# Attention stage of an attention and mixture-of-experts kernel: small matmul jobs moved to other slots and another PSUM bank

**Profile.** The page is one execution under the profiler, slowest core; times in us unless marked ns, Lnnn a source line. Parts: engine busy times, 40 slices in busy tenths (PEclk is TensorE's granted clock), DMA queues, the critical chain, the costliest instruction groups (busy, mean ns, idle before and its releaser), DMA issues. The chain is left out here.

```text
span 1263.2 us, 20824 instructions
## 1 busy us (share of the span) xinstructions
PE 1192.0 (94%) x5372; PEld 650.9 (52%) x5373; DVE 698.9 (55%) x1243; ACT 494.2 (39%) x922; POOL 782.8 (62%) x526
## 2 busy tenths in 40 slices
PE   5999999999999999999969999699999999999995
PEld 2445545555545555544439999444444444444442
DVE  4776776776776776776427644144444433433332
ACT  1456666666666666666633222011111111111110
POOL 1487887887887887888860377335555544454443
PEclk7799999999999999999979999799999999999998
DMA  6567668667668668667326985534454555556651
GB/s 187 141 168 213 185 179 214 185 179 210 182 181 214 180 177 218 184 180 190 130 109 228 373 314 169 172 94 144 145 167 150 170 168 181 193 176 195 193 204 49
DMA packets 116747, 230.26 MB, mean 182 GB/s; under 512 B 19230, under 2 KB 22046, under 8 KB 116704
## 3 DMA queue, kind: packets, MB, share of 16 engines
q1 hardware_dynamic: 85216, 160.35, 43.0%
q0 software_dynamic: 23936, 54.72, 14.3%
q10 hardware_dynamic: 7552, 14.68, 3.4%
HBM read 150.14 MB, written 98.39 MB: 197 GB/s over the span
## 5 line engine op out<-in xcount | busy, mean ns | idle before, releaser
L762 DVE TENSOR_REDUCE row_max<-bank 128x1 f32<-128x512 f32 x512 | 342.3, 686 | 165.1 <-PE bank L582 164.2
L695 ACT ACTIVATE probsT<-bank 128x512 f32<-128x512 f32 x512 | 299.8, 596 | 204.1 <-PE bank L594 200.8
L451 POOL TENSOR_TENSOR key_sum<-key_sum,probsT 128x1024 f32<-128x1024 f32 x128 | 300.2, 2376 | 0.1
L582 PE MATMUL bank<-k_stack,q_stack 96*128 96x512 f32 x512 | 278.3, 547 | 14.9 <-DMA q_stack<-q_hi 6.6
L1506 PE MATMUL bank<-gate_up_sb,rows_T 128*128 x576 | 273.3, 597 | 1.6 <-ACT rows_T L1453 1.6
L447 POOL TENSOR_TENSOR key_sum<-probsT 128x1024 f32<-128x1024 f32 x64 | 151.5, 2378 | 114.8 <-ACT probsT L695 114.8
L594 PE MATMUL bank<-q_stack,k_stack 99*128 99x512 f32 x512 | 207.4, 406 | 1.7 <-ACT probsT L695 1.5
L1371 POOL DMA_INDIRECT out<-rows_final,slot_info x72 | 73.1, 1015 | 189.1 <-DVE rows_final L1429 158.7
L582 PEld LDWEIGHTS bank<-k_stack,q_stack 96*128 96x128 f32 x512 | 98.1, 192 | 178.4 <-DVE row_max L762 138.6
L1460 ACT ACTIVATE gated<-bank 128x256 f32<-128x256 f32 x72 | 27.7, 384 | 361.9 <-PE bank L1506 361.9
L1506 PEld LDWEIGHTS bank<-gate_up_sb,rows_T 128*128 128x128 f32 x576 | 104.7, 192 | 106.5 <-issue 106.5
(11 more groups left out here) (139 smaller groups left out, 1368.6 us busy)
## 6 DMA issues: line engine op xcount, KB each, us to landing
expert_rows_dram<-zero_rows SPq DMA_DIRECT2D x16, 1152.0 KB, 7.2
expert_rows_dram<-rows_out SPq DMA_DIRECT2D x72, 256.0 KB, 2.5
k_stack<-hi_dram SPq DMA_DIRECT2D x60, 256.0 KB, 6.6
q_stack<-hi_dram SPq DMA_DIRECT2D x60, 256.0 KB, 7.1
x_row<-in_x SPq DMA_DIRECT2D x16, 512.0 KB, 3.8
rows_ext_dram<-hid SPq DMA_DIRECT2D x16, 512.0 KB, 5.7
hidT_dram<-hidT SPq DMA_DIRECT2D x16, 512.0 KB, 2.9
tok<-hidT_dram SPq DMA_DIRECT2D x16, 512.0 KB, 6.1
```

Of the source, the lines that this page charges most:

```text
L451: nc.gpsimd.tensor_tensor(total, total, probs(k), ALU.add).then_inc(added, 1)
L582: nc.tensor.matmul(logit_bank[i % 2][:, :], q_stack[par][g][0:K_LOGIT, h, q * P:(q + 1) * P], k_stack[par][g][0:K_LOGIT, h, :], start=True ...
L695: nc.scalar.activation(probsT[:, j, :], key_bank[j % 2][:, :], ACT.Exp, scale=SCALE).then_inc(probs_ready, 1)
L762: nc.vector.tensor_reduce(row_max[g][:, i:i + 1], logit_bank[i % 2][:, :], AX.X, ALU.max)\
```

**Old kernel.**

| what | value |
| --- | --- |
| time, median of 3 runs | 1268.74 us (1265.4 to 1270.77) |
| the profiled execution's own time | 1265.4 us |
| its span in the profile | 1263.2 us |
| TensorE busy over the span | 1192.0 us (94%) |
| VectorE, ScalarE, GpSimd busy | 698.9 (55%), 494.2 (39%), 782.8 us (62%) |
| stretch 320 to 360 us: TensorE, VectorE, ScalarE, GpSimd busy | 39.84, 28.55, 24.73, 32.20 us |
| granted TensorE clock in that stretch | 1.00 |
| reductions of logits tiles (`row_max`) | 512, mean 686 ns |
| exponentials (`probsT`) | 512, mean 596 ns |

**Reference program.**

```python
# x: (16, 256, 512), cond: (16, 512) of 0 and 1
def cond_ref(x, mask, Wq, Wo):          # 8 heads, dk = 32
    xt = jnp.transpose(x, (0, 2, 1))
    q = xt @ Wq.T
    qh = q.reshape(B, T, NH, dk).transpose(0, 2, 1, 3)
    scores = scale * jnp.einsum('bhqd,bhkd->bhqk', qh, qh)
    logits = (scores * cmask + (1.0 - cmask) * NEG) * rmask
    attn = jax.nn.softmax(logits, axis=-1)
    ctx = jnp.einsum('bhqk,bhkd->bhqd', attn, qh)
    out = ctx.transpose(0, 2, 1, 3).reshape(B, T, D) @ Wo.T
    return jnp.transpose(out, (0, 2, 1))

def ffn_ref(h):                         # shared expert + 8 experts, top 2 by router
    ...
x = x + ffn_ref(cond_ref(x, cond, Wq, Wo))
```

**Change tried.**

`prev_hid1` starts in slot 16 instead of 15. `v0` goes from slot 16 to slot 19 and is copied out there, no longer in slot 17. `prev_router` goes from misc bank 1 to misc bank 0, where its predecessor is `max0`. VectorE issues `lower_max` one slot earlier (after the reduction of slot 11 of a group) and `normalise` one slot earlier (after that of slot 12).

```diff
--- before.py
+++ after.py
@@ -42,10 +42,10 @@
 
 MISC = [("v1", (2, 3), 0), ("proj1", (4, 7), 1), ("prev_sums1", (9,), 0), ("prev_hid0", (10, 14), 1),
         ("max1", (11,), 0),
-        ("prev_hid1", (15, 18), 0), ("v0", (16,), 1), ("proj0", (20, 22), 1), ("prev_hidT0", (23,), 0),
-        ("sums0", (25,), 0), ("prev_hidT1", (26,), 1), ("max0", (27,), 0), ("prev_router", (28, 30, 31), 1)]
+        ("prev_hid1", (16, 18), 0), ("v0", (19,), 1), ("proj0", (20, 22), 1), ("prev_hidT0", (23,), 0),
+        ("sums0", (25,), 0), ("prev_hidT1", (26,), 1), ("max0", (27,), 0), ("prev_router", (28, 30, 31), 0)]
 MASKED_AT = {"proj1": 8, "proj0": 23}
-EMPTIED_AT = {"proj1": 8, "v0": 17, "proj0": 24}
+EMPTIED_AT = {"proj1": 8, "proj0": 24}
 
 MISC_SETUP = [("wqT", 0), ("p0", 1), ("p1", 0), ("first_v0", 1), ("woT", 0), ("p2", 1), ("first_max0", 0)]
 MISC_TAIL = [("tail_sums1", 0), ("tail_hid0", 1), ("tail_hid1", 0), ("tail_hidT0", 0), ("tail_hidT1", 1),
@@ -814,10 +814,10 @@
                         turn_sums(sums, c)
                     if j == 10:
                         invert(sums, c, 2 * bs + gs)
-                if j == 12 and maxi in names:
+                if j == 11 and maxi in names:
                     b1, _, g1 = place(b, 0, g, 1)
                     lower_max(b1, g1, maxi, misc_count(b, kind, maxi))
-                if j == 13 and sums in names:
+                if j == 12 and sums in names:
                     if g == 1 and kind != FIRST:
                         dve.wait_ge(written[BANK_OF["prev_hid1"]], misc_count(b, kind, "prev_hid1") + 1)
                     normalise(bs, gs)
```

**Forecast.** TensorE was taken to set the attention stage's pace. Two new waits, about 10 and 9.5 us, were summed as 19; slack may return a quarter, leaving plus 15 us: 1284 us, range 1271 to 1292.

**After the run.** New time over old: 1.0096, so slower.

The changed kernel takes 1279.33 us (median of 4 runs, 1278.2 to 1279.71) against 1268.28 us for the kernel before in the same measurement: 11 us more, ratio 1.0096 with a 95% interval of 1.0078 to 1.0115.

The account below looks back on a forecast made before the run.

Parts of the forecast that it names:

- Router behind max0: Slot 28: router's first part in bank 0 must follow max_lo, delaying the next logits load 0.6 to 0.7 us, fifteen times, about 9.5 us.
- v0 in slot 19, proj0 in 20: Slot 20: TensorE waits about 0.7 us to load proj0 until ScalarE copies v0 out; fourteen rows, about 10 us.
- The earlier VectorE jobs: Attention stage: the earlier normalise brings nothing, since the projection it feeds did not wait; no term for the earlier lower_max.
- The allowance for slack: Attention stage: later slack, such as occasional waits for stack loads, may return a quarter of the 19 us.
- The strongest way to the other side: Slots 15 to 18: hidden TensorE gaps; more evenly spread heavy slots return 1 us a row, queues absorb both waits: about 1260 us.

**Why the prediction was right, and where a step of it failed.**

The forecast was 1284 us, slower by 15 us, within 1271 to 1292; measured were 1279.33 us, slower by 11.05.

**The main cause.** Two small jobs were put directly behind the job whose PSUM bank they reuse: the router behind the transposed row maxima (max0), and a part of the query projection (proj0) behind the transposed values (v0). TensorE, which sets the pace of the attention, then waits for another engine to empty the bank. A slot is one of the 32 steps of a batch row. In each row the slot with the router's first part grew from 1.27 to 1.91 us and the slot with proj0's first part from 1.34 to 1.97 us. With the router alone put back into its old bank the kernel took 1269.67 us and its attention stage 8.45 us less than in the changed kernel; with v0 and the second half of the output projection alone put back it took 1271.39 us and 8.44 us less. The two add up to 16.9 us. The kernel before with only the two VectorE jobs moved, which has neither stall, has 17.0 us less attention than the changed kernel.

**Router behind max0: right.** The prediction said 0.6 to 0.7 us a row, from the end of VectorE's reduction and the length of `max_lo`, the VectorE job that empties the bank of the maxima; measured were 0.64. It counted fifteen rows. The trace has 14 such waits, since the last row computes no max0 for a next row: 8.45 us where 9.5 were put down. The stall would probably be longer without the earlier `max_lo` of the same change: in the kernel before it ran at 339.16 us, 1.24 behind the start of the router at 337.92. What the router's new bank costs without that move no run shows.

**v0 in slot 19, proj0 in 20: right in mechanism, a little too large.** The prediction read ScalarE's queue as three jobs of 0.6 us, the copy of the output projection (hid), an exponential and the copy of v0, and expected TensorE to wait 0.7 us. The three took 1.57 us and not 1.8, as each began before the record of the one ahead had ended. The slot took 0.63 us more, 8.44 us in all where 10 were put down. Moving v0's transposes is free by itself (0.43 us less in their old slots, 0.44 more in the new one). With v0 left in its new slot and only proj0 started one slot later the kernel took 1273.44 us, 5.9 us less than the changed one: most of the cost is the missing distance between the two jobs, not the slot of v0. The load of proj0 still came 0.14 us behind the end of the copy there, so that a small rest of the wait stayed. By the Trainium skill, page "PSUM — Partial Sum Buffer", section "Engine vs sequencer instructions", ScalarE's and VectorE's queues are strictly first in, first out and matmuls start and complete in program order. The trace agrees: the v0 copy ran at 295.57, behind the hid copy of 294.60 and the exponential of 295.10, and the next logits, which do not need that copy, were loaded at 296.85, behind proj0, although TensorE had loaded nothing in the 0.81 us before 296.31.

**The earlier VectorE jobs: the step that failed.** The prediction looked at `normalise` (the softmax division of the context) alone, found nobody waiting for it, and wrote that the move brings nothing. For the earlier `lower_max`, which writes `max_lo`, it put down nothing and gave no reason. That job releases SyncE, which waits for it ahead of its further transfers, among them the stacks (keys and queries laid out for the logits). With only the two VectorE moves made, the stacks were asked for 0.6 us earlier, the slot that waits for them fell from 1.70 to 1.37 us, and the kernel took 1262.19 us against 1267.05 (ratio 0.996, interval 0.993 to 0.999); its attention stage was 3.22 us shorter. Each move alone gained nothing that can be measured, against 1267.0 us for the kernel before: with `lower_max` alone 1266.5 us, as the output projection then waited 14 times for `normalise`, and with `normalise` alone 1267.06.

**The allowance for slack** was a quarter of 19 us, for later slack such as occasional waits for stack loads. The place was right, but the early VectorE jobs alone account for the gain there: the stack wait shrank with neither stall present. Whether the stalls without the early VectorE jobs would have hidden it too, no run shows. The gain was 3.2 us by the attention stage and 4.9 by the medians, where 4 to 5 were allowed. So the allowance made up for the step that failed; that the total came near is in part luck.

**The sum.** In the attention stage 8.45 + 8.44 - 3.22 = 13.7 us, and the two traces differ there by 13.8. Single traces are not as exact as this looks: the kernel before and the one with `normalise` alone early, which take the same time, differ by 1.8 us in that stage, and the medians of before and after differ by 11. The prediction had 10 and 9.5, called 19 in all, less about 4.

**The strongest way to the other side** was that hidden TensorE gaps in slots 15 to 18 would be filled and give back 1 us a row. They gave back only 0.43 us, and slot 19 took 0.44. TensorE's matmul busy share showed the cost only in part. From 80 to 600 us it was 99.1% before and 97.0% after, while a row became 2.6% longer (37.94 to 38.92 us); but the slot of proj0 grew by 0.63 us, and only 0.38 us of it show as idle time ahead of the matmul. The Trainium skill, page "Perfetto Trace Analysis", section "Identifying the Most-Contended Engine", states that matmul busy share is not a good measure of how near TensorE is to its limit. In that slot the trace agrees; the spacing of the weight loads showed what the busy share left out.

**What to carry to other kernels.**

When a job is moved in a software pipeline, price the wait for the previous user of its buffer: start where the emptying engine's queue stands at that moment, add what it has in front, and compare with when the consumer would be ready. Moving v0, the producer, was free here, and one slot of distance between it and the next user of the bank took most of the stall away. Ask of every small job moved earlier which queue it releases, the DMA queue included, and who then waits for the job that it pushed back.

**What the runs showed of the hardware beyond that.**

Short transposes are cheap for TensorE next to long matmuls: four 128x128 transposes cost it 0.43 us net in a slot, though the trace lists them with 0.60 us. This is worked out from the slots: without v0's transposes slots 14 to 18 took 0.43 us less, and slot 19, with them, 0.44 more.

The stretch between the attention and the shared expert, in large part idle for TensorE, took from 24.9 to 28.1 us in eight profiles with the same work in it. Much of that hangs on where the granted clock stands when the last six matmuls of the output projection run. TensorE idles for 4 us after the attention (639.2 to 643.2 us before, 653.4 to 657.4 after), and the clock falls to the lower of its two levels, 1.2 GHz. In the kernel before it was at 0.50 from 640 to 646.8 us and back at 1.00 when the six began at 647.82; they took 2.84 us. In the kernel after it was at 0.50 from 655.8 to 665.9 us; the six began at 662.00 and took 4.79. In the four traces in which the six took 2.84 us the stretch took 24.9 to 26.4 us, in the four others (4.6 to 5.2 us) 27.2 to 28.1. A single profile's span is therefore uncertain by some 3 us here, and the stage's own length is the better measure of such a change, though it too can differ by 1.8 us between two traces that should be alike (594.53 and 596.30).
